# One transposed weight loaded from GpSimd's queue, and four score steps set three and four slots apart

### Which function is being tuned?

```python
xn = layernorm(x)
q, k = xn @ Wq + bq, xn @ Wk + bk
pq = pool(softmax((q @ Wqa + bqa) / 8, tokens), q)         # per head
qk = k * pq
pk = pool(softmax((qk @ Wka + bka) / 8, tokens), qk)
s  = (pk * q) @ Wt + bt + q
y  = square(relu(xn @ Wfc.T)) @ Wproj.T
g  = silu(mean of 5 spike steps of a leaky unit driven by y)
out = x + s * g
```

### What was edited?

SyncE no longer loads the eight pieces of the second transposed weight. GpSimd issues each load itself at the same slot and casts it two slots later, not three, with a semaphore of its own. The first four scores are now in the order of blocks 2, 0, 3, 1 at slots 87, 90, 93 and 97, where they were 2, 3, 0, 1 at 88, 90, 92 and 96; SyncE's reload of XS for block 1 waits for two scores instead of three.

```diff
-QSC_ORDER = (2, 3, 0, 1) + tuple(range(4, NB))
-QSC_AT = {88: 2, 90: 3, 92: 0, 96: 1} | {prep_slot(m) + 11: m for m in range(4, NB)}
+QSC_ORDER = (2, 0, 3, 1) + tuple(range(4, NB))
+QSC_AT = {87: 2, 90: 0, 93: 3, 97: 1} | {prep_slot(m) + 11: m for m in range(4, NB)}
 # SyncE
-                if g in WK_AT:
-                    i = WK_AT[g]
-                    sp.wait_ge(sem["wqc"], i)
-                    if i == 8:
-                        sp.wait_ge(sem["qsc"], 4)
-                    sp.dma_start(XS[:], WqkT_d[i]).then_inc(sem["lw2"], 16)
                 if g in (76, 91):
...
-                        sp.wait_ge(sem["qsc"], 3)
+                        sp.wait_ge(sem["qsc"], 2)
 # GpSimd
-                if g - 3 in WK_AT:
-                    i = WK_AT[g - 3]
+                if g in WK_AT:
+                    i = WK_AT[g]
+                    po.wait_ge(sem["wqc"], i)
                     if i == 8:
+                        po.wait_ge(sem["qsc"], 4)
+                    po.dma_start(XS[:], WqkT_d[i]).then_inc(sem["lwk"], 16)
+                if g - 2 in WK_AT:
+                    i = WK_AT[g - 2]
+                    if i == 8:
                         po.wait_ge(sem["spk"], 10)
-                    po.wait_ge(sem["lw2"], 16 * (i - 5))
+                    po.wait_ge(sem["lwk"], 16 * (i - 7))
                     po.tensor_copy(HR[:, i * 1024:(i + 1) * 1024], XS[:]).then_inc(sem["wqc"], 1)
```

More of the change, by code:

```diff
@@ L84 @@
 DMA_SEMS = (["li", "lc"] + [f"x{i}" for i in range(8)] + [f"w{i}" for i in range(NSTG)] + [f"v{i}" for i in range(6)]
-            + ["lw0", "lw1", "lw2", "lq", "le", "lk0", "lk1", "lwt", "lf0", "lf1", "st_f0", "st_f1", "st_f2", "st_f3", "st_t0", "st_t1", "st_t2", "st_t3", "st_xn", "st_xt"]
+            + ["lw0", "lw1", "lw2", "lwk", "lq", "le", "lk0", "lk1", "lwt", "lf0", "lf1", "st_f0", "st_f1", "st_f2", "st_f3", "st_t0", "st_t1", "st_t2", "st_t3", "st_xn", "st_xt"]
             + [f"lp{i}" for i in range(6)]
```

### Where does the old version spend its time?

One profiled execution on the slowest core, in us unless ns is written; L12 is line 12 of the kernel. 1 busy time (PEld: TensorE's weight loads), 2 busy tenths in 40 slices (PEclk: granted clock), 3 DMA queues, 4 the chain that ended last, 5 costly groups with the idle time before them and its releaser, 6 DMA issues.

```text
span 1156.6 us, 23994 instructions; the slowest of 8 cores (1147.0 to 1156.6 us)
## 1 busy us (share of the span) xinstructions
PE 1103.6 (95%) x8198; PEld 709.4 (61%) x8338; DVE 642.3 (56%) x1123; ACT 300.0 (26%) x711; POOL 124.2 (11%) x141
## 2 busy tenths in 40 slices
PE   2998999998999999999999999999999999999998
PEld 1443466675776677666767766777655555555664
DVE  4562076684767543563534365442475776875744
ACT  2331022433444221212121212222322222222221
POOL 2655440021000000000000000000010000000000
PEclk9998999998999999999999999999999999999999
DMA  7998852576344235102534401210255555544211
GB/s 244 329 334 274 267 168 77 188 223 195 123 174 174 102 108 167 57 19 75 167 109 147 147 10 47 83 65 1 101 181 202 187 196 200 186 171 181 74 55 56
DMA packets 53064, 169.55 MB, mean 147 GB/s; under 512 B 6338, under 2 KB 6466, under 8 KB 52434
## 3 DMA queue, kind: packets, MB, share of 16 engines
q1 hardware_dynamic: 41504, 128.50, 33.8%
q0 software_dynamic: 6400, 22.55, 4.9%
q10 hardware_dynamic: 5042, 16.96, 3.7%
HBM read 127.61 MB, written 40.37 MB: 145 GB/s over the span
## 4 chain that ended last, share of the span: by engine, by line
PE 88%; DMA 6%; DVE 2%; issue 2%; POOL 1%; ACT 1%; SPq 0%; DVEq 0%; ACTq 0%; POOLq 0%
PE PS L530 31%; PE PS L542 31%; PE PS L683 9%; PE PS L508 5%; PE PS L496 4%; DMA XS<-WqkT 3%; PE PS L654 2%; DMA AB<-Wfc 1%; PE PS L620 1%; DMA X<-x 1%; PE PS L569 1%; PE PS L480 1%; DVE SMF L956 1%; POOL HR L451 1%; PE PS L639 1%
## 5 line engine op out<-in xcount | busy, mean ns | idle before, releaser
L530 PE MATMUL PS<-XNF,AB 128*128 128x256 bf16 x3584 | 465.3, 273 | 0.0
L542 PE MATMUL PS<-AB,RBH 128*128 128x512 bf16 x1688 | 440.4, 380 | 10.7 <-DVE YS L994 4.0
L530 PEld LDWEIGHTS PS<-XNF,AB 128*128 128x128 bf16 x3584 | 351.2, 98 | 135.3 <-issue 1.1
L1162 DVE TENSOR_TENSOR RBH<-RBH 128x256 bf16<-128x256 f32 x448 | 196.6, 439 | 349.4 <-ACT RBH L915 346.3
L915 ACT ACTIVATE RBH<-PS 128x256 f32<-128x256 f32 x448 | 171.6, 384 | 667.3 <-PE PS L530 654.9
L542 PEld LDWEIGHTS PS<-AB,RBH 128*128 128x128 bf16 x1792 | 161.7, 97 | 139.9 <-issue 15.1
L1026 DVE SCALAR_TENSOR_TENSOR CNT<-YS,CNT 128x1024 bf16<-128x1024 f32 x104 | 126.5, 1216 | 0.0
L683 PE MATMUL PS<-HR 128*128 128x512 bf16 x482 | 114.7, 379 | 1.6
L683 PEld LDWEIGHTS PS<-HR 128*128 128x128 bf16 x512 | 49.9, 98 | 47.6 <-issue 0.5
L421 POOL DMA_DIRECT2D cnt_scratch<-CNT x22 | 12.2, 555 | 495.5 <-DVE CNT L1026 495.5
L508 PE MATMUL PS<-AB,HR 128*128 128x512 bf16 x250 | 57.2, 388 | 8.2 <-ACT XNF L804 5.7
(11 more groups left out here) (135 smaller groups left out, 650.7 us busy)
## 6 DMA issues: line engine op xcount, KB each, us to landing
X<-x SPq DMA_DIRECT2D x60, 512.0 KB, 4.0
AB<-Wfc SPq DMA_DIRECT2D x32, 512.0 KB, 12.0
out<-X POOLq DMA_DIRECT2D x30, 512.0 KB, 3.0
AB<-Wproj SPq DMA_DIRECT2D x16, 512.0 KB, 15.6
HR<-xn_scratch SPq DMA_DIRECT2D x16, 512.0 KB, 4.6
xtm_scratch<-XT ACTq DMA_DIRECT2D x13, 512.0 KB, 4.0
cnt_scratch<-CNT POOLq DMA_DIRECT2D x26, 256.0 KB, 3.1
HR<-cnt_scratch SPq DMA_DIRECT2D x26, 256.0 KB, 4.5
```

Of the source, the lines that this page charges most:

```text
L530: ins = pe.matmul(PS[4 + j % 2][:, 0:256], fc_cols(j, c), xnf(b)[:, c * 256:(c + 1) * 256], start=(c == 0), stop=(c == 7))
L542: ins = pe.matmul(PS[2 * t + nh][:], h2[:, t * 128:(t + 1) * 128], AB2[:, j * 1024 + nh * 512:j * 1024 + (nh + 1) * 512], start=(j == 0), ...
L1162: ve.tensor_mul(h2_slot(g), rr, rr).then_inc(sem["sqr"], 1)
```

### How fast was the old version?

| measure | value |
|---|---|
| time, median of 3 runs | 1157.3 us (fastest 1155.13) |
| profiled execution | 1158.17 us, span of the slowest core 1156.6 us |
| spans of cores 0 to 7 | 1147.0, 1150.4, 1148.7, 1151.6, 1149.8, 1153.2, 1156.6, 1148.5 us |
| granted clock, lowest and highest core | 0.994 (core 6), 0.998 (cores 0 and 3) |
| core 6: TensorE busy | 1103.6 us, 95% |
| core 6: VectorE, ScalarE, GpSimd busy | 642.3, 300.0, 124.2 us |

### Did it help?

The edit hardly moved the run time (-0.35%).

The changed kernel takes 1152.49 us (median) against 1157.32 us before. The ratio is 0.9965, 95% interval 0.9951 to 0.9978: faster by 0.35%, about 4 to 5 us. The forecast was 1149 us; the time lies within the range of 1145.5 to 1154.5, but the gain is about half of the 8.3 us forecast.

What follows compares the result with a forecast made beforehand. TensorE bounds the stretch, idle only where VectorE is late. Core 6: 1156.6 - 7 - 2.8 = 1146.8 us; core 1: 1147.6; with 1.6 us of execution time above span, the slowest core gives 1149 us, range 1145.5 to 1154.5.

Steps and rivals of the forecast that it cites:

- The main cause: Core 6, SyncE's queue: `x` loads behind cast-waiting weight loads; TensorE's 4.0 us standstill plus about 3 us of clock, 7 us, vanish.
- nearly all of the 2.8 us should go: First scores, every core: two 1.4 us waits for VectorE to empty the bank nearly vanish with slots three and four apart.
- A term put at nothing: GpSimd's queue: its casts are needed seventy slots later, so its waits were to cost nothing.
- The forecast span of the slowest core: After the change: core 1 at 1147.6 us, above core 6 at 1146.8 us.
- the forecast's core: Core 1, forecast at 1147.6 us after the change, from a span of 1150.4 us before.
- the longest of the others: Among faster cores, with the `x` wait short or absent, core 1 was taken as longest, span 1150.4 us.
- The strongest way to the other side: Block 1's score, slot 97: XS not yet reloaded; 3 us wait, clock drop, core 6's wait left: about 1161 us.
- The approach of taking the slowest core apart from the others: Core 6 was to lose 7 and 2.8 us; faster cores, with the `x` wait short or absent, were forecast separately.

### Why was the prediction half right?

Times below count from marks on TensorE's timeline: slot 85, where it spreads a bias; slot 101, its first transposes of block 5; and its last transposes.

**The main cause was named rightly, and removing it is worth the whole gain.** The prediction said that loads of `x` stood on SyncE's queue behind weight loads that wait for casts, that VectorE then waits for `x` and TensorE for VectorE, and that the standstill also costs clock, 7 us on the slowest core. Between slot 101 and the last transposes that core took 165.0 us before and 158.0 us after, 7 us less, and all eight cores now take 158.0 us there. With the weight moved to GpSimd and the scores left in their old places the kernel took 1152.29 us, 0.9966 of the time before, against 0.9965 for the whole change. With the weight left on SyncE and only its pieces set six slots apart instead of three it took 1152.26 us (0.9958). So the cause is the wait inside SyncE's queue, and a second queue is not needed. The scores' new places alone, with the weight left as it was, brought the kernel to 1153.2 us (0.9975), by way of the same wait: the first weight load left SyncE 1.9 us sooner on every core. Next to the moved weight that adds nothing.

**The step that failed: "nearly all of the 2.8 us should go" at the scores.** Two scores waited 1.4 us each for VectorE's copy of the score before, and slots three and four apart were to end that. The two waits went, but the stretch from slot 85 to slot 101 was 33.94 us before and 33.85 us after on core 6, and on no core did it change by more than about 0.1 us: the term was worth 0.1 us. TensorE gained 2.8 us and gave it back in two new waits, 1.0 us for a normalisation at the transposes of slot 93 and 1.6 us at the score of block 4 in slot 99. The prediction read the two waits and looked at the gaps between the first four scores. It did not follow TensorE to the next instructions that need VectorE. Moving block 1's score to slot 97 left block 4's, at 99, only two slots behind it, a gap as short as the ones that had been widened. The prediction also took distance for the cure. With the changed kernel's copy of each score moved ahead of the other work of its slot on VectorE, the stretch fell to 32.15 to 32.32 us and the kernel took 1150.27 us: 1.7 us, more than half of the 2.8, were to be had through the order in VectorE's queue. The Trainium skill (Perfetto Trace Analysis, "Tensor Engine Instruction (MATMUL, LD_WEIGHTS)") says that VectorE takes its instructions strictly first in, first out; this run agrees, since a copy of 0.18 us had cost 1.6 us by its place alone.

**A term put at nothing: 0.6 us at the end.** The prediction let GpSimd's part cost nothing, since its casts are needed seventy slots later. But with the eight weight loads issued by GpSimd the span ends 6.4 to 6.5 us after the start of the last final matmul on every core, and 5.8 to 6.0 us after it with them on SyncE. The difference lies in the DRAIN that closes GpSimd's program: it takes 7.57 to 7.59 us instead of 6.92 to 6.93, and before and after the change it ends 0.23 us before the span does. An unused semaphore added to the kernel before did not change it.

**The sum, put right.** The forecast span of the slowest core was 1147.6 us and the measured one 1151.1, a miss of 3.5 us: 2.7 us (2.8 - 0.1) from the scores, 0.6 us from the end, 0.2 us because the slowest core reached slot 85 at 188.4 us where the forecast's core had reached it at 188.25. The forecast took core 1, with 1150.4 us, for the longest of the others; cores 5 and 3 were longer (1153.2 and 1151.6 us), but with waits for the copy of `y` of 1.9 and 1.7 us. Without the 3.9 and 2.5 us by which their stretch from slot 101 to the last transposes was too long they come to 1149.3 and 1149.1 us, so the slip did no harm.

**The strongest way to the other side did not come.** It was that block 1's score would find its input not yet reloaded. No core shows a wait for it; the score of slot 97 ran at 212.78 us, 7.9 us after its load was issued at 204.84 us and 2.4 us after that had landed.

**The approach of taking the slowest core apart from the others held.** The loads of `x` left late on all eight cores, but on cores 0, 1 and 7 they landed early enough for TensorE not to wait, and these cores did not gain: their time from slot 85 to the end was 962.1 to 962.2 us before and is 962.6 to 962.9 us on all cores now, 0.6 us longer on average, for the end. The change is a gain because the metric is the slowest core.

### What carries over to other kernels?

A queue that issues loads in order should hold no wait for another engine's work ahead of a load with a deadline: reorder, space out or move the waiting one, and look at the chain of waits on every core, since here the slowest of eight lost 7 us by it and three lost nothing. Before counting a removed wait as gain, follow the engine to its next two or three needs of the same partner; if the partner works in order, moving the small instruction ahead of the large ones there may do more than distance. Cut all cores' timelines at the same marks and compare stretch by stretch: it shows 0.1 us where the total scatters by several.

### What was not expected of the hardware?

- Eight loads of 512 KB issued by GpSimd instead of SyncE made GpSimd's DRAIN at the end of the program take 7.57 to 7.59 us instead of 6.92 to 6.93, and the span end 0.6 us later on all cores, though the last of these loads is issued near 268 us. Why the DRAIN grows with them is not shown; it stays open.
- Loads of the same size took a median 10.3 us to land when they left late on core 6, into a DMA share of 0.95 and 0.97, and 4.7 us in the changed kernel. I had counted the late issue only. That the crowding made them slow is likely but was not tested by itself.
- A standstill of TensorE of 4.0 us cost core 6 about 7 us in all, and one of 1.5 us cost another core 3.5 us, with the granted clock at 0.50 to 0.57 in the window that shows it worst, towards the lower of the two levels, 1.2 GHz. Where TensorE stood 0.6 us the clock stayed at 1.00 and the core lost 0.9 us. The length of the standstill alone does not decide: core 3 of the kernel before stood 1.7 us, kept 1.00 in every window of 4 us around it, and lost 2.5 us.
- The time to reach slot 85 scatters between 184.6 and 190.4 us over all cores and kernels profiled; with the late loads gone, this start decides which core is slowest.
